# First attention over raw image tokens, the value projection behind it: a conv, attention and expert kernel on eight Trainium2 cores

## Chip, cores and metric

The kernel runs on all 8 cores of one Trainium2 chip. Each core works on 4 of the 32 images and exchanges nothing with the others. The metric is the device time in microseconds of the slowest core, median of several runs.

## The reference

For each image of 128 channels and 32 x 32 pixels (1024 tokens):

```python
h = group_norm(x, gn_w, gn_b)                       # 32 groups of 4 channels, per channel: h = s*x + shift
q, k, v = split(qkv_w @ h + qkv_b)
attn = softmax(q.T @ k * C**-0.5)                   # 1024 x 1024, rows sum to 1
x = x + proj_w @ (v @ attn.T) + proj_b              # first attention, with residual
t = tokens(x)
t = t + cosine_attention(layer_norm(t))             # softmax((xn xn.T)**2) @ x
t = t + shared_expert(layer_norm(t)) + routed_experts(layer_norm(t))   # 8 experts, top 2
```

The output keeps the shape of the input, and everything is float32.

## The kernel before

The four images n = 0 to 3 are in flight together, and each engine's program is one long list of steps whose order is written out by hand. A step waits on semaphores only, so within an engine a late step holds up all behind it. PSUM has three slots of two banks and two accumulators `total[0]` and `total[1]`. The list `USES` gives the slots out in turn (`PLACE`: use i has slot i modulo 3), and `fill` makes a step of TensorE wait until the use three places earlier has been read. `SUMS` orders the uses of the accumulators.

For one image the steps are these. `load_image` (channels on partitions) and `load_tokens` (tokens on partitions, `imageT`) bring the image in twice. `channel_moments`, `group_means`, `group_variance`, `group_rstd` and `group_scale` make the group norm's `gn_scale` and `gn_shift`, `h_exact` makes `h_full`, and `h_high` and `h_lo_half` split it into a high and a low part of type fp32r. `queries` multiplies by a query-key matrix folded from the weights, `query_hi` and `query_lo` read the result, and `scores(n, t)` makes 128 rows of scores in 1.37 us or so of TensorE. `row_max` (VectorE) and `exp0` (ScalarE) follow.

`project_values(n)` (L867) multiplies `h_full` by `vp`, the value weights already folded with the output projection: eight float32 matmuls, read to `values` by `read_values` on ScalarE. `attend(n, t)` (L894) multiplies `values` by the exponentials, and its output has channels on partitions. `read_attended` copies it to SBUF, `turn_attended(n, k)` (L912) transposes a half of it, four tiles at a time, back to tokens on partitions, and `add_attended` divides by the row sums and adds `imageT`, to which `bias_tokens` on GpSimd had added the folded bias row.

The exponentials have to be transposed ahead of `attend`. For image 0 TensorE does it (`turn_weights`, `read_turned`). For images 1 to 3 VectorE transposes 32 x 32 blocks (`transpose_blocks`, L1269) and transfers move the blocks (`move_blocks`, four issues each, 16 such steps an image, most of them on the queue of SP, L347, some on ScalarE's).

The second attention is `turn_cosine`, `gram`, `exp1`, `context_tile` and `add_context`. The experts are `turn_normed2`, `normed2_hi`, `normed2_lo`, `route`, `shared`, `expert(n, k, q)`, `gate_silu`, `gated`. The routing weights take a path of their own: `logits_less_max`, `pick_experts`, `combine_picks` (VectorE), `turn_combine` (TensorE), `read_combine` (ScalarE), `spread_store` to DRAM (L316), `spread_load` back, spread over partitions in four pieces (k, h) of two issues each (L327, L647), then `weigh` on GpSimd (k = 0, L454) or VectorE (k = 1, L1347). `down(n, k, q)` is the last product (L989 the shared part, L993 the routed one), `write_result` adds it and `store_result` stores it.

TensorE's two levels of clock are 1.2 and 2.4 GHz.

Of the kernel before, what the change touches and what calls it, by code (L numbers as in the profile page):

```python
# [31 lines left out]
    ("groups", 0), ("fold_queries", 0), ("fold_values", 0), ("query", 0), ("value", 0), (("scores", 0), 0),  # L32
    (("scores", 1), 0), (("scores", 2), 0), (("turned", 0), 0), (("scores", 3), 0), (("turned", 1), 0),
    (("turned", 2), 0), ("groups", 1), (("turned", 3), 0), (("scores", 4), 0), (("scores", 5), 0), (("scores", 6), 0),
    (("turned", 4), 0), (("scores", 7), 0), (("turned", 5), 0), ("query", 1), (("turned", 6), 0), (("turned", 7), 0),
    (("scores", 0), 1), (("scores", 1), 1), (("scores", 2), 1), (("scores", 3), 1), ("attended", 0),
    (("scores", 4), 1), ("value", 1), (("scores", 5), 1), ("groups", 2), (("scores", 6), 1), (("scores", 7), 1),
    ("cosine", 0), ("query", 2), (("gram", 0), 0), (("scores", 0), 2), (("scores", 1), 2), (("scores", 2), 2),
    (("gram", 1), 0), (("scores", 3), 2), (("gram", 2), 0), (("scores", 4), 2), (("gram", 3), 0), ("attended", 1),
    (("scores", 5), 2), (("gram", 4), 0), ("value", 2), (("gram", 5), 0), (("gram", 6), 0), (("scores", 6), 2),  # L40
    (("scores", 7), 2), ("groups", 3), (("gram", 7), 0), ("query", 3), ("normed2", 0), ("cosine", 1), ("router", 0),
    ("shared", 0), ("combine", 0), ("attended", 2), (("expert", 0, 0), 0), (("expert", 0, 1), 0),
    (("expert", 0, 2), 0), (("expert", 0, 3), 0), (("expert", 1, 0), 0), ("value", 3), (("expert", 1, 1), 0),
    (("expert", 1, 2), 0), (("gram", 0), 1), (("expert", 1, 3), 0), (("scores", 0), 3), (("scores", 1), 3),
    (("scores", 2), 3), (("gram", 1), 1), (("scores", 3), 3), (("gram", 2), 1), (("gram", 3), 1), (("gram", 4), 1),
    (("scores", 4), 3), (("gram", 5), 1), (("scores", 5), 3), (("gram", 6), 1), (("scores", 6), 3),
    (("scores", 7), 3), (("gram", 7), 1), ("cosine", 2), ("normed2", 1), ("router", 1), ("shared", 1), ("combine", 1),
    ("attended", 3), (("expert", 0, 0), 1), (("expert", 0, 1), 1), (("expert", 0, 2), 1), (("expert", 0, 3), 1),
    (("expert", 1, 0), 1), (("gram", 0), 2), (("expert", 1, 1), 1), (("gram", 1), 2), (("expert", 1, 2), 1),
    (("expert", 1, 3), 1), (("gram", 2), 2), (("gram", 3), 2), (("gram", 4), 2), (("gram", 5), 2), (("gram", 6), 2),  # L50
    (("gram", 7), 2), ("cosine", 3), (("gram", 0), 3), (("gram", 1), 3), (("gram", 2), 3), (("gram", 3), 3),
    (("gram", 4), 3), ("normed2", 2), (("gram", 5), 3), ("router", 2), (("gram", 6), 3), (("gram", 7), 3),
    ("shared", 2), (("expert", 0, 0), 2), ("combine", 2), (("expert", 0, 1), 2), (("expert", 0, 2), 2),
    (("expert", 0, 3), 2), (("expert", 1, 0), 2), (("expert", 1, 1), 2), (("expert", 1, 2), 2), (("expert", 1, 3), 2),
    ("normed2", 3), ("router", 3), ("shared", 3), ("combine", 3), (("expert", 0, 0), 3), (("expert", 0, 1), 3),
    (("expert", 0, 2), 3), (("expert", 0, 3), 3), (("expert", 1, 0), 3), (("expert", 1, 1), 3), (("expert", 1, 2), 3),
# [15 lines left out]
def build(nc, x, x_tokens, gn_w, gn_b, qkv_w, qkv_b, proj_w, proj_b, router, s_gate, s_up, s_down, w_gate, w_up, w_down,  # L72
          scratch, out):
    ctx = ExitStack()
    with ctx:
# [48 lines left out]
        values = sb("values", [P, T, C])  # L124
        attended = sb("attended", [P, N])
        imageT = sb("imageT", [P, T, C])
# [77 lines left out]
        tokens_loaded = sem("tokens_loaded")  # L204
# [12 lines left out]
        attended_turned = sem("attended_turned")  # L217
# [60 lines left out]
        def _(eng):  # L278
# [18 lines left out]
            def load_tokens(n):  # L297
                if n > 0:
                    slot, before = place(n - 1, "attended")
                    eng.wait_ge(slot_read[slot], before + 1)  # L300
                eng.dma_start(imageT[:, :, :], x_tokens[n]).then_inc(tokens_loaded, 16)
# [50 lines left out]
            load_tokens(0)  # L352
            load_image(1)
            load_experts()
            load_image(2)
            move_blocks(1, 0, 1)
            move_blocks(1, 0, 0)
            move_blocks(1, 0, 3)
            move_blocks(1, 1, 0)
            move_blocks(1, 1, 2)  # L360
            move_blocks(1, 1, 1)
            move_blocks(1, 2, 2)
            move_blocks(1, 2, 3)
            move_blocks(1, 2, 0)
            load_image(3)
            move_blocks(1, 3, 0)
            move_blocks(1, 3, 3)
            move_blocks(1, 3, 2)
            load_tokens(1)
            move_blocks(2, 0, 1)  # L370
            move_blocks(2, 0, 0)
            move_blocks(2, 0, 3)
            move_blocks(2, 0, 2)
            load_tokens(2)
            move_blocks(2, 1, 0)
            move_blocks(2, 1, 2)
            move_blocks(2, 1, 1)
            move_blocks(2, 1, 3)
            move_blocks(2, 2, 2)
            move_blocks(2, 3, 2)  # L380
            move_blocks(2, 2, 1)
            move_blocks(2, 3, 1)
            move_blocks(2, 3, 0)
            move_blocks(2, 3, 3)
            spread_store(0)
            spread_load(0, 0, 0)
# [1426 lines left out]
```

## Time and profile before

| | |
|---|---|
| time, median of 3 runs | 359.12 us (358.77 to 359.19) |
| span of the profiled execution, slowest core | 355.6 us |
| spans of the eight cores | 354.6 to 355.6 us |
| time around the span, if the profiled execution took the median | 3.5 us |
| busy: TensorE matmul, weight load, VectorE, ScalarE, GpSimd | 97%, 87%, 64%, 51%, 17% |
| granted TensorE clock, mean of the span, by core | 0.990 to 0.995 of full |

The span runs from a core's first to its last instruction. The profiled execution's own time was not measured apart from its span, so the difference of the two medians, 359.12 - 355.6, stands for what lies around it. Busy times are from the hardware profiler. Matmuls overlap in the pipeline, so a matmul's listed duration is longer than the pace at which the next one follows; the pace is seen in the chain of waits.

### The profile page before, as it was taken

What the parts mean: (1) busy time and instruction counts of PE and PEld (TensorE: products, weight loads), DVE (VectorE), ACT (ScalarE), POOL (GpSimd) and SP (SyncE); (2) the same over time, 40 slices, a digit from 0 to 9 for tenths busy, and PEclk for the clock granted to TensorE, in tenths of its full rate; (3) what the DMA queues carried; (4) which work ended last, traced back from release to release, by engine and by line L of the source; (5) the groups of instructions that cost most, each with busy time, mean ns of one, the idle gap of its engine ahead of it and who ended that gap; (6) DMA issues with size and microseconds to landing.
All of it is one profiled execution on the core that took longest, in us unless ns stands there. A gap on an engine that the chain in (4) does not pass through costs nothing.

```text
span 355.6 us, 6187 instructions; the slowest of 8 cores (354.6 to 355.6 us)
## 1 busy us (share of the span) xinstructions
PE 343.2 (97%) x2301; PEld 308.8 (87%) x2301; DVE 226.8 (64%) x593; ACT 180.0 (51%) x260; POOL 59.2 (17%) x56
## 2 busy tenths in 40 slices
PE   5799999999999999999999999999999999999996
PEld 4679989788898999888899999888899999888785
DVE  2576489988896886757748286645632635578543
ACT  1466762465776515336785312349865767234320
POOL 2300000330205410025120010031300100250050
PEclk9899999999999999999999998999999999999999
DMA  5320105565555352081154535052100000730281
GB/s 148 103 63 2 62 1 132 120 131 132 131 117 130 71 125 45 8 212 24 41 153 91 118 70 125 6 155 83 60 2 0 3 0 2 154 85 31 45 220 65
DMA packets 27630, 29.02 MB, mean 82 GB/s; under 512 B 7184, under 2 KB 20944, under 8 KB 27600
## 3 DMA queue, kind: packets, MB, share of 16 engines
q1 hardware_dynamic: 22912, 24.10, 27.8%
q10 hardware_dynamic: 4688, 4.53, 5.0%
q8 instruction: 18, 0.29, 0.4%
q14 instruction: 12, 0.10, 0.1%
HBM read 13.80 MB, written 2.23 MB: 45 GB/s over the span
## 4 chain that ended last, share of the span: by engine, by line
PE 86%; SPq 4%; DVE 3%; DMA 3%; ACT 2%; issue 1%; ACTq 1%; DVEq 0%
PE total L939 16%; PE total L894 13%; PE slot L820 8%; PE slot L821 8%; PE total L993 8%; PE slot L823 8%; PE slot L814 5%; PE slot L816 5%; PE slot L815 5%; SPq L347 4%; PE total L989 2%; DMA proj_b_rows<-in_L_conv_proj_b 2%; PE slot L904 2%; PE slot L961 1%; PE slot L963 1%; PE slot L867 1%
## 5 line engine op out<-in xcount | busy, mean ns | idle before, releaser
L894 PE MATMUL total<-e0T,values 128*128 128x128 f32 x512 | 62.9, 280 | 1.0 <-ACT values L534 0.5
L894 PEld LDWEIGHTS total<-e0T,values 128*128 128x128 f32 x512 | 61.2, 195 | 2.8 <-issue 0.8
L939 PEld LDWEIGHTS total<-x,e 128*128 128x128 f32 x512 | 59.7, 192 | 1.1
L939 PE MATMUL total<-x,e 128*128 128x128 f32 x512 | 60.2, 275 | 0.0
L1261 DVE TENSOR_REDUCE negmax<-slot 128x1 f32<-128x1024 f32 x32 | 38.9, 1221 | 18.9 <-PE slot L823 18.2
L554 ACT ACTIVATE e<-slot,negmax 128x1024 f32<-128x1024 f32 x32 | 35.6, 1113 | 25.3 <-DVE negmax L1261 16.0
L578 ACT ACTIVATE e<-slot 128x1024 f32<-128x1024 f32 x32 | 32.6, 1018 | 22.0 <-PE slot L823 21.0
L604 ACT ACTIVATE silu<-slot 128x512 f32<-128x512 f32 x32 | 19.2, 599 | 38.1 <-PE slot L816 35.9
L454 POOL TENSOR_TENSOR e0T<-e0T 128x512 f32<-128x512 f32 x16 | 21.4, 1359 | 101.2 <-DMA e0T<-combine_scratch 100.9
L580 ACT ACTIVATE e<-e 128x1024 f32<-128x1024 f32 x32 | 33.9, 1060 | 0.9
L1340 DVE TENSOR_TENSOR e0T<-silu,slot 128x512 f32<-128x512 f32 x32 | 21.9, 684 | 19.0 <-ACT silu L604 18.8
L1269 DVE STREAM_TRANSPOSE blocks<-e 128x1024 f32<-128x1024 f32 x24 | 29.5, 1233 | 5.3 <-DMA e0T<-blocks 4.2
L993 PE MATMUL total<-routed_down,e0T 128*128 128x128 f32 x256 | 32.4, 278 | 0.0
L993 PEld LDWEIGHTS total<-routed_down,e0T 128*128 128x128 f32 x256 | 30.6, 191 | 1.6
L820 PE MATMUL slot<-h_hi,u_hi 128*128 128x512 f32 x64 | 26.5, 415 | 1.1 <-DVE u_lo L1327 0.7
L821 PE MATMUL slot<-h_lo,u_hi 128*128 128x512 f32 x64 | 25.1, 392 | 0.0
L481 POOL TENSOR_TENSOR ln_pow<-ln_base,exponents 128x16 f32<-128x16 f32 x4 | 11.6, 2909 | 52.0 <-DVE ln_base L1504 52.0
L820 PE MATMUL slot<-cos_hi 128*128 128x512 f32 x48 | 20.0, 418 | 0.0
L823 PE MATMUL slot<-h_hi,u_lo 128*128 128x512 f32 x64 | 19.8, 391 | 0.0
L821 PE MATMUL slot<-cos_lo,cos_hi 128*128 128x512 f32 x48 | 18.8, 393 | 0.0
L461 POOL TENSOR_TENSOR imageT<-imageT,vp_bias_rows 128x1024 f32<-128x1024 f32 x4 | 9.6, 2396 | 44.9 <-DMA imageT<-in_x_tokens 41.4
L1302 DVE SCALAR_TENSOR_TENSOR tokens<-total,e_rrows,tokens 128x128 f32<-128x128 f32 x32 | 8.7, 343 | 12.0 <-PE total L939 12.0
(175 smaller groups left out, 594.5 us busy)
## 6 DMA issues: line engine op xcount, KB each, us to landing
e0T<-blocks SPq DMA_DIRECT2D x160, 64.0 KB, 2.0
e0T<-combine_scratch SPq DMA_DIRECT2D x24, 256.0 KB, 6.5
image<-in_x SPq DMA_DIRECT2D x8, 256.0 KB, 3.9
imageT<-in_x_tokens SPq DMA_DIRECT2D x4, 512.0 KB, 4.5
e0T<-blocks ACTq DMA_DIRECT2D x32, 64.0 KB, 2.1
out<-tokens SPq DMA_DIRECT2D x8, 256.0 KB, 2.0
e0T<-combine_scratch ACTq DMA_DIRECT2D x8, 256.0 KB, 4.6
e<-in_L_ffn_W_gate SPq DMA_DIRECT2D x1, 256.0 KB, 4.4
```

The lines of the kernel that those rows point to most:

```text
L554: eng.activation(e0[:, t % 2, :], whole(slot), ACT.Exp, bias=negmax[:, t:t + 1], accum_out=den[:, t:t + 1]).then_inc(slot_read[slot], 1)
L578: eng.activation(e1[:, t, :], whole(slot), ACT.Square).then_inc(slot_read[slot], 1)
L580: eng.activation(e1[:, t, :], e1[:, t, :], ACT.Exp, accum_out=e1_rows[:, n % 2, t:t + 1])\
L820: eng.matmul(slots[slot][:, k, :], a_hi, b_hi[:, cols(k)], start=True, stop=False)
L821: eng.matmul(slots[slot][:, k, :], a_hi, b_lo[:, cols(k)], start=False, stop=False)
L823: last = eng.matmul(slots[slot][:, k, :], a_lo, b_hi[:, cols(k)], start=False, stop=True)
L894: last = eng.matmul(total[k][:, tile(j)].rearrange("p (a j) -> p a j", a=QUADS), values[:, m, :], exps[:, m], start=(m == 0), stop=(m == T ...
L939: last = eng.matmul(total[k][:, tile(j)], e1[:, t, tile(i)], x1[n % 2][:, t, :], start=(t == 0 and j == 0), stop=(t == T - 1 and j == TK - ...
L993: last = eng.matmul(total[k][:, tile(j)], hidden[:, q, tile(k * TK + j)], routed_down[:, q, :], start=False, stop=(q == Q - 1 and j == TK ...
L1261: eng.tensor_reduce(negmax[:, t:t + 1], whole(slot), AX.X, ALU.max, negate=True).then_inc(max_done, 1)
L1269: eng.transpose(blocks[:, pair % 2, :, half, :].rearrange("p c (m j) -> p m c j", j=32), e0[:, t % 2, :].rearrange("p (m c i) -> p m c i", ...
L1340: eng.tensor_tensor(hidden[:, q, cols(k)], silu[:, slot, :], slots[slot][:, 1, :], ALU.mult)\
```

## The change

- `attend` sums the raw tokens `imageT` in place of `values`. `project_values`, `read_values` and the tile `values` go.
- `turn_attended` becomes `project_attended`: the four transposes of a half become four float32 matmuls of the attended channels by `vp_scaled[n]`, which is `vp` with each row multiplied by the group norm's scale (`scale_values`, ScalarE). This works since the softmax rows sum to 1 after the division and h = scale * x + shift.
- The shift's part is one row: `project_shift(n)`, one matmul of `gn_shift` by `vp`, and `read_shift(n)` on VectorE, which adds the bias row. `bias_tokens` adds it to the tokens into a new tile `skip`.
- `imageT` has two buffers. `load_tokens(0)` is issued behind the expert weights, the others earlier than before (n = 3 at another place among the moves).
- The orders of all engines, `USES` and the transfers' orders are written anew.
- The DMA scratch is given as 1024 bytes.

```diff
-            def project_values(n):
+            def project_shift(n):
+                eng.wait_ge(gn_step, GN_STEPS * (n + 1))
...
-                for t in range(T):
-                    last = eng.matmul(slots[slot][:, t // TK, tile(t % TK)], h_full[:, tile(t)], vp[:, :],
-                                      start=True, stop=True)
-                last.then_inc(slot_filled[slot], 1)
+                slot = fill(n, "shift")
+                eng.matmul(slots[slot][:, 0, 0:C], gn_shift[:, 0:1].broadcast_to([P, P]), vp[:, :], start=True, stop=True)\
+                   .then_inc(slot_filled[slot], 1)
...
-                    last = eng.matmul(total[k][:, tile(j)]..., values[:, m, :], exps[:, m],
+                    last = eng.matmul(total[k][:, tile(j)]..., imageT[n % 2][:, m, :], exps[:, m],
...
-            def turn_attended(n, k):
+            def project_attended(n, k):
+                if k == 0:
+                    eng.wait_ge(vp_scaled_done, n + 1)
...
-                    last = eng.transpose(slots[slot][:, k, tile(j)], attended[:, tile(t)], ident[:, :])
+                    last = eng.matmul(slots[slot][:, k, tile(j)], attended[:, tile(t)], vp_scaled[:, n, :],
+                                      start=True, stop=True)
...
+            def scale_values(n):
+                eng.wait_ge(gn_step, GN_STEPS * (n + 1))
...
+                eng.activation(vp_scaled[:, n, :], vp[:, :], ACT.Copy, scale=gn_scale[:, 0:1]).then_inc(vp_scaled_done, 1)
...
+            def read_shift(n):
+                slot, before = place(n, "shift")
+                eng.wait_ge(slot_filled[slot], before + 1)
+                if n > 0:
+                    eng.wait_ge(tokens_biased, n)
+                eng.tensor_tensor(shift_rows[:, :], slots[slot][:, 0, 0:C], vp_bias_rows[:, :], ALU.add)\
+                   .then_inc(slot_read[slot], 1)
...
             def load_tokens(n):
-                if n > 0:
-                    slot, before = place(n - 1, "attended")
-                    eng.wait_ge(slot_read[slot], before + 1)
+                if n > 1:
+                    eng.wait_ge(total_filled[K - 1], SUM_PLACE["attended", n - 2] + 1)
+                    eng.wait_ge(tokens_biased, n - 1)
```

Of the orders, these parts matter below (steps as the lists name them, `-` before and `+` after):

```diff
 TensorE, start
-            group_means(0), fold_queries(), fold_values(), warm_up(2), warm_up(1), queries(0), project_values(0)
+            fold_queries(), group_means(0), warm_up(2), fold_values(), warm_up(1), queries(0), project_shift(0)
 VectorE, start and image 1
-            group_scale(0), folded_queries_lo()
+            folded_queries_lo(), group_scale(0)
-            row_max(1, 0), row_max(1, 1), row_max(1, 2), transpose_blocks(1, 0), divide(0, 1), transpose_blocks(1, 1)
+            row_max(1, 0), row_max(1, 1), transpose_blocks(1, 0), transpose_blocks(1, 1), row_max(1, 2), row_max(1, 3)
 SP
-            load_image(0), load_group(), load_tokens(0), load_image(1), load_experts(), load_image(2), move_blocks(1, 0, 1)
+            load_image(0), load_group(), load_image(1), load_experts(), load_tokens(0), load_image(2), move_blocks(1, 0, 1), load_tokens(1)
-            spread_load(3, 0, 0), (3, 0, 1), (3, 1, 0), (3, 1, 1), store_result(2, 1)
+            spread_load(3, 0, 0), (3, 0, 1), store_result(2, 1), spread_load(3, 1, 0), (3, 1, 1)
 TensorE and ScalarE, routing weights of image 0
-            attend(2, 7), turn_combine(0), turn_attended(2, 0), expert(0, 0, 0), turn_attended(2, 1)
+            attend(2, 7), project_attended(2, 0), project_attended(2, 1), turn_combine(0), expert(0, 0, 0)
-            read_combine(0), gate_silu(0, 0, 0)
+            gate_silu(0, 0, 0), read_combine(0)
 TensorE, the routes of images 1 and 3, and the end
-            turn_normed2(1), attend(3, 4), route(1), attend(3, 5)
+            turn_normed2(1), attend(3, 4), attend(3, 5), route(1)
-            turn_normed2(3), down(2, 0, 1), down(2, 0, 2), route(3), down(2, 0, 3)
+            turn_normed2(3), down(2, 0, 1), down(2, 0, 2), down(2, 0, 3), route(3)
-            expert(3, 1, 2), down(3, 0, 0), expert(3, 1, 3), down(3, 0, 1), (3, 0, 2), (3, 0, 3), down(3, 1, 0) to (3, 1, 3)
+            expert(3, 1, 3), down(3, 0, 0), (3, 1, 0), (3, 0, 1), (3, 1, 1), (3, 0, 2), (3, 0, 3), (3, 1, 2), (3, 1, 3)
```

## Rows read from the trace of the kernel before

**Rows 1.** The page: span, and busy time by engine.

```profile
span 355.6 us, 6187 instructions; the slowest of 8 cores (354.6 to 355.6 us)
PE 343.2 (97%) x2301; PEld 308.8 (87%) x2301; DVE 226.8 (64%) x593; ACT 180.0 (51%) x260; POOL 59.2 (17%) x56
```

**Rows 2.** Chain of waits: start us, us, what; the pace of TensorE.

```profile
97.49 0.44 PE slot L912 x4
...
102.94 1.79 PE slot L867 x16
```

**Rows 3.** Timeline of the start: start us, us, engine, line, operation, [idle before <-releaser].

```profile
10.54 0.28 DVE L1231 SCALAR_TENSOR_TENSOR qk_lo<-slot,qk_hi 128x128 fp32r<-128x128 f32 x1
...
14.70 1.95 PE L867 MATMUL slot<-vp,h_full 128*128 128x128 f32 x16
...
16.05 1.28 DVE L1327 SCALAR_TENSOR_TENSOR u_lo<-slot,qk_bias,u_hi 128x1024 fp32r<-128x1024 f32 x1 [2.67 <-ACT u_hi L620]
...
17.39 0.50 PE L820 MATMUL slot<-h_hi,u_hi 128*128 128x512 f32 x1 [0.74 <-DVE u_lo L1327]
...
18.96 2.00 SPq L280 DMA_DIRECT2D routed_down<-in_L_ffn_W_down  x4
```

**Rows 4.** The page's DMA issues: KB each, median us to landing.

```profile
imageT<-in_x_tokens SPq DMA_DIRECT2D x4, 512.0 KB, 4.5
```

**Rows 5.** Timeline at the first block moves of image 1.

```profile
51.48 1.21 DVE L1269 STREAM_TRANSPOSE blocks<-e 128x1024 f32<-128x1024 f32 x1
...
59.71 17.55 SPq L347 DMA_DIRECT2D e0T<-blocks  x27
...
79.08 2.02 PE L894 MATMUL total<-e0T,values 128*128 128x128 f32 x16 [0.40 <-DMA e0T<-blocks]
```

**Rows 6.** Timeline of the routing weights of image 0.

```profile
145.85 0.51 SPq L316 DMA_DIRECT2D combine_scratch<-combineT  x1
...
149.34 5.26 SPq L327 DMA_DIRECT2D e0T<-combine_scratch  x8
...
151.74 0.60 ACT L604 ACTIVATE silu<-slot 128x512 f32<-128x512 f32 x1 [0.80 <-PE slot L816]
...
155.58 2.54 POOL L454 TENSOR_TENSOR e0T<-e0T 128x512 f32<-128x512 f32 x2 [25.51 <-DMA e0T<-combine_scratch]
...
157.62 1.16 PE L989 MATMUL total<-shared_down,shared_hidden 64*128 64x128 f32 x8
```

**Rows 7.** Waits: engine, line, released by: us in total, times, longest.

```profile
PE slot L961 <- DVE x_lo L1321: 1.2, 2, 0.6
...
PEld slot L814 <- DVE tokens L1289: 0.6, 2, 0.3
```

**Rows 8.** Core 0 by stretch: us, TensorE busy (instructions), granted clock, DMA share, GB/s.

```profile
213.00:219.00 6.00, 5.41 (x48) 0.99 0.71 177
219.00:226.00 7.00, 7.00 (x45) 0.77 0.07 15
```

**Rows 9.** The same columns on core 2.

```profile
219.00:226.00 7.00, 7.00 (x58) 1.00 0.15 32
```

**Rows 10.** Timeline of core 2 ahead of the last context tiles of image 0.

```profile
117.50 1.25 DVE L1269 STREAM_TRANSPOSE blocks<-e 128x1024 f32<-128x1024 f32 x1 [2.37 <-DMA e0T<-blocks]
...
122.72 1.49 PE L939 MATMUL total<-x,e 128*128 128x128 f32 x11 [0.72 <-ACT e L580]
```

**Rows 11.** Timeline of the end of core 0.

```profile
331.12 0.48 SPq L316 DMA_DIRECT2D combine_scratch<-combineT  x1
...
332.94 5.82 SPq L327 DMA_DIRECT2D e0T<-combine_scratch  x8
...
345.29 1.29 DVE L1347 TENSOR_TENSOR e0T<-e0T 128x512 f32<-128x512 f32 x2 [2.61 <-DMA e0T<-combine_scratch]
...
348.07 1.29 DVE L1347 TENSOR_TENSOR e0T<-e0T 128x512 f32<-128x512 f32 x2 [0.89 <-DMA e0T<-combine_scratch]
...
352.46 0.69 DVE L1353 TENSOR_TENSOR tokens<-total,tokens 128x512 f32<-128x512 f32 x1 [2.50 <-PE total L993]
```

More of the change, by code:

```diff
@@ L504, in _ @@
             ln2_powers(0)
-            for i in range(0, 4):
+            bias_tokens(3)
+            for i in range(0, 3):
                 weigh(0, 0, i)
             ln1_powers(2)
-            bias_tokens(3)
+            weigh(0, 0, 3)
             ln2_powers(1)
@@ L514, in _ @@
             weigh(2, 0, 0)
-            weigh(2, 0, 1)
             ln2_powers(3)
-            weigh(2, 0, 2)
-            weigh(2, 0, 3)
+            for i in range(1, 4):
+                weigh(2, 0, i)
             for i in range(0, 4):
@@ L668, in _ @@
             query_hi(0)
-            read_values(0)
+            scale_values(0)
             for i in range(0, 3):
@@ L773, in _ @@
             gate_silu(1, 1, 3)
-            for i in range(2, 7):
+            for i in range(2, 8):
                 exp1(2, i)
@@ L1075, in _ @@
             scores(2, 7)
+            group_means(3)
             context_tile(0, 2)
-            group_means(3)
             context_tile(0, 3)
+            gram(0, 7)
             context_tile(0, 4)
-            gram(0, 7)
-            for i in range(5, 8):
-                context_tile(0, i)
+            context_tile(0, 5)
+            project_shift(3)
+            context_tile(0, 6)
+            context_tile(0, 7)
             queries(3)
@@ L1148, in _ @@
             attend(3, 7)
+            project_attended(3, 0)
             turn_combine(1)
-            turn_attended(3, 0)
-            expert(1, 0, 0)
-            turn_attended(3, 1)
-            for i in range(1, 4):
+            project_attended(3, 1)
+            for i in range(0, 4):
                 expert(1, 0, i)
+            gram(2, 0)
             expert(1, 1, 0)
-            gram(2, 0)
             expert(1, 1, 1)
@@ L1192, in _ @@
             gram(3, 7)
+            context_tile(3, 3)
             shared(2)
-            context_tile(3, 3)
+            turn_combine(2)
             expert(2, 0, 0)
-            context_tile(3, 4)
-            turn_combine(2)
-            for i in range(5, 8):
+            for i in range(4, 8):
                 context_tile(3, i)
@@ L1562, in _ @@
             query_lo(0)
-            for i in range(0, 3):
+            read_shift(0)
+            for i in range(0, 4):
                 row_max(0, i)
             channel_moments(1)
-            row_max(0, 3)
             group_variance(1)
@@ L1776, in _ @@
                 gated(3, 1, i)
-            weigh(3, 1, 0)
-            weigh(3, 1, 1)
+            for i in range(0, 3):
+                weigh(3, 1, i)
             gated(3, 1, 3)
-            weigh(3, 1, 2)
             weigh(3, 1, 3)
```

475 lines of the change are left out of this document (243 added, 232 removed).

## The prediction

> **What bounds the kernel now.** I read the page first: TensorE is busy 97% of a 355.6 us span, and nothing else is above 64% of it outside the weight loads that run under the matmuls [rows 1]. The chain of waits then says at what pace TensorE works. Four transposes of `turn_attended` take 0.44 us, 0.11 us each, and the sixteen records of `project_values` take 1.79 us; eight matmuls leave sixteen records, so one float32 matmul of 128 x 128 costs two paces, 0.22 us [rows 2]. So a microsecond taken from TensorE is a microsecond of time, except where something else ends last. The timelines, by stretch, show four such places:
> - The start: TensorE ends the value matmuls at 16.65 and waits 0.74 us for `query_lo` [rows 3].
> - Image 1's moves: SP issues 27 transfers without a break from 59.71 to 77.26, 0.65 us each, and `attend(1, 4)` at 79.08 waits for the last of them to land [rows 5].
> - The two routes: `route` waits 0.6 us twice for `normed2_lo` [rows 7]. Behind the first of these, core 0's granted clock falls: its mean is 0.77 from 219 to 226 us, 45 instructions where core 2, at full clock, does 58 [rows 8, 9]. A mean of 0.77 over 7 us between the levels 1.2 and 2.4 GHz is 3.2 us at 1.2, which lose 1.6 us of work. Core 2 instead lost time before: VectorE's `transpose_blocks` waited 2.37 us for block moves, and `context_tile` then 0.72 us for its exponential [rows 10].
> - The end: the routing weights of image 3 are stored at 331.12, spread from 332.94, and VectorE's last two waits for them end at 345.29 and 348.07; the last `write_result` starts at 352.46 [rows 11].
>
> **The change, part by part.** *Work of TensorE.* Gone are 4 x 1.79 = 7.14 us of value matmuls. The 32 transposes (4 x 0.89 = 3.57 us) become 32 matmuls (4 x 1.79 = 7.14), so 0.89 more an image, 3.57 in all. `project_shift` adds one matmul, 0.22 us, four times: 0.89. `attend` keeps its matmuls, form and count. The net is -2.68 us [rows 2]. The Trainium skill (TensorE: Matmul & The Clock Gate, Terms) says that its transpose mode makes a float32 transpose four times faster. Taken from the transpose's 0.89 an image, a projection would be 3.57, and the four together 7.1 us dearer than I sum; the row of this kernel's own float32 matmuls says twice, and the sum goes by it.
>
> *Image 0's part of this is worth nothing.* Its value matmuls lie from 14.70 to 16.65 under `query_hi` and `query_lo`, which end at 17.33 and release `scores(0, 0)` at 17.39 [rows 3]. The projection's 0.89 is paid later in full. In its place comes an idle TensorE of some 2.4 us, a rival below. `folded_queries_lo` (0.28 us at 10.54) moves ahead of `group_scale`, into the wait for GpSimd's power, and `h_exact` behind it starts earlier: +0.2 us.
>
> *The tokens of image 0.* `load_tokens(0)` now stands behind the expert weights, whose last issues end at 20.96 [rows 3]. With 4.5 us to landing [rows 4] they are there at 25.5; `attend(0, 0)` is due at about 26. No cost, or up to 1 us if the weights ahead of it hold it up. `bias_tokens(0)` waits for them too, with `group_rstd(1)` behind it on GpSimd, due only at 29. No cost.
>
> *Up to image 1's moves.* TensorE wins 1.79 (values) and pays 0.89 (projection of image 0) and 2 x 0.22 (shifts), 0.45 in all, by `attend(1, 4)`. SP must allow it. Its run begins when `transpose_blocks(1, 1)` is done, 52.7 [rows 5]. The new VectorE order takes `row_max(1, 2)` from ahead of it, 1.2 us, while `read_shift` (0.28) and the later scores take about 0.4 back. `load_tokens(1)` adds one issue to the run (0.65). SP is left 0.2 to 0.3 ahead: I count +0.25, and the remaining 0.2 of TensorE's gain ends in the same wait. Between nothing and 0.45.
>
> *Images 1 to 2, 79 to 133 us.* Values 1.79 less projection 0.89 less shift 0.22: +0.68. VectorE has `read_shift` more; SP loses a `load_tokens` ahead of image 2's second pair of moves, the place where core 2 waited [rows 10], so that wait should go there as the clock's fall goes on core 0.
>
> *133 to 170 us.* Values of image 3 less projection of image 2: +0.9. In both expert stages a weight load of `expert` waits 0.3 us for `add_attended` [rows 7]; with both projections ahead of the experts this is over: +0.5. Against it stands the routing path of image 0. `turn_combine(0)` comes behind two projections (1.79 us), and `read_combine` behind the first `gate_silu`: one expert 1.40 (0.80 idle and 0.60 busy between silus) and the silu 0.60 [rows 6]. The store is some 3.4 us later against its image's `attend`. Before, the first piece landed 9.7 us after the store's issue and `weigh` ran from 155.58; TensorE was at `down` at 157.62, its routed part 1.1 later [rows 6]. So the slack was 158.7 less the first `weigh`'s end, 156.9: 1.8 us. Now TensorE comes there 0.5 later (projections +0.9, `gram(1, 0)` +1.4, values -1.8), which makes 2.3 against 3.4: a wait of 1.1, and up to 0.5 at the next `weigh` of 1.27. If the store takes the 1.8 us seen at the end [rows 11] and not 3.5, there is none. Between 0 and 1.6; I take -1.2, near the row of the same place.
>
> *170 to 300 us.* Projection of image 3: -0.89. `attend(3, 5)` goes ahead of `route(1)` and covers its wait: +0.6 [rows 7]. Then the stretch before and in the route is denser and the clock should hold: +1.6 on core 0 [rows 8], nothing at least. `down(2, 0, 3)` covers `route(3)` in the same way.
>
> *The end.* By before's clock the routing weights of image 3 leave at the same place within 0.2: VectorE's picks decide. `store_result(2, 1)` now stands ahead of the last two pieces: 256 KB more where eight of 256 KB take some 10 us, +1.2. The piece that releases `weigh(3, 1, 0)` lands at 346.5, and 0.69 later `down(3, 1, 0)` may run. This step now stands second in the row of the last eight, and TensorE, which would be there at 344.7, waits 2.4 us for it. Seven routed steps of 0.89 follow: 353.4 against 352.46, -1.0. Without the store's effect it is 352.2, +0.25. I take -0.7. The waits removed at `route(3)` and at the first expert of image 3 are lost in this: they only make TensorE wait longer.
>
> Sum: 0.2 + 0.25 + 0.68 + 0.9 + 0.5 - 1.2 - 0.89 + 0.6 + 1.6 - 0.7 = 1.94 us. The span is 355.6 and 3.5 us lie around it, which I hold fixed: 359.12 - 1.94 = 357.2 us.
>
> What I cost at nothing: `scale_values` and the lost `read_values` (ScalarE, 51% busy), `bias_tokens` into `skip`, the second buffer, the scratch size.
>
> **The rivals.**
> - *A fall of the clock stays, or comes at a new place: 358.8.* Between `queries(0)` and `scores(0, 0)` TensorE had 1.95 us of value matmuls and now has 0.22 [rows 3]. On core 0 the fall followed a stretch with 0.6 us of waiting and the narrow matmuls of a route [rows 7, 8]; an idle of 2.4 us is longer. It costs 1.6 us as there, since at half clock the scores fall behind VectorE. Or the route's narrow matmuls do it alone. Against it: two of the four routes had no wait [rows 7], and core 0's fall came at one that had. The Trainium skill (TensorE: Matmul & The Clock Gate, "Why this matters for your kernels") warns of idle gaps between bursts of matmuls, after which the clock is half. By that rule the removed value matmuls had a use; the sum then is 1.94 - 1.6 = 0.3.
> - *Slower: the last transfers, 360.2.* SP's queue is in order and the end hangs on it. If the stores of image 2 push the last piece's landing out further, each microsecond is one of time. Forecast is a landing at 349.3 by before's clock; from 351.2 on nothing is won, and at 352.3, 4.2 later than before, the time is 360.2. For it: the path is already the last one in [rows 11]. Against: SP's stores are small and the transfers run at a steady pace.
> - *All of it: 355.3.* Neither `down(0, 0, 0)` nor the end waits, and the sum is 1.94 + 1.2 + 0.7 = 3.8. Against: both transfers do start later.
> - *No change, 359.0.* SP's issue run and VectorE, not TensorE, pace images 1 and 2, and new orders only move the waits; then only the start and the routes are won and the end eats them.
>
> **How the numbers follow.** Forecast 0.38, a clock fall 0.30, slower end 0.14, all of it 0.10, no change 0.08. About 0.2% (0.7 us) is what a measurement of this kernel can tell from no change. Faster by more: 0.36 + 0.10 + 0.3 of the clock case (0.09) = 0.55, rounded 0.56. Within: 0.02 + 0.16 + 0.08 = 0.26. Slower: 0.14 + 0.04 = 0.18. The range reaches from the all-of-it case, 355.4, to near the slow one, 359.8; it leaves out most of the slow case and a little below. The forecast's own range is 356.2 to 358.3, from the bounds of the two transfer waits.
>
> **What the changed profile would show.** TensorE busy 2.7 us less. `scores(0, 0)` at about 17.2, idle ahead of it near 2.4. `attend(1, 4)` at about 78.6, still released by a transfer. `store` of image 0's routing weights some 3 us later against `attend(2, 7)` and a wait for GpSimd's `weigh` at the first `down`. No wait at `route(1)` and `route(3)`, clock 1.00 there. In the end a TensorE wait of about 2 us between the first `down` of each half. The prediction is wrong if the clock falls early, if `attend(0, 0)` waits for its tokens, or if VectorE's new order holds slots.

## The result, and the profile after

The changed kernel takes 367.84 us (median of three runs, 365.81 to 368.43; a fourth took 369.14), the kernel before 359.12 beside it: a ratio of 1.0223 (95% interval 1.0182 to 1.0263), slower. Forecast were 357.2 us and a range of 355.4 to 359.8. (In some runs one die shows a lower clock than the other and the time is longer, as in the fourth run here: such runs are left out of every time and ratio below, and where a set or a profile has no other, only the cores of its undisturbed die are read.)

The cores tell the first thing. Before, all eight took 354.6 to 355.6 us. After, they lie 9 us apart, and the time of the kernel is that of the slowest. Spans and mean granted clock of the changed kernel, three of eight cores:

```profile
core 1: 355.2 us, clock 0.995
...
core 5: 356.0 us, clock 0.995
core 6: 364.1 us, clock 0.975
```

The page of the changed kernel, slowest core (core 6): span, and busy time by engine (answers to [rows 1]):

```profile
span 364.1 us, 6152 instructions; the slowest of 8 cores (355.2 to 364.1 us)
...
PE 345.5 (95%) x2277; PEld 308.2 (85%) x2277; DVE 231.5 (64%) x597; ACT 176.9 (49%) x260; POOL 57.4 (16%) x56
```

All cores run the same orders, so whatever makes core 6 slower than core 1 happens by timing. TensorE's waits on core 6, longest first (engine, line, released by: us in total, times, longest):

```profile
PE slot L825 <- DVE e0T L1362: 3.4, 1, 3.4
PE total L1014 <- POOL group_mean L451: 3.3, 1, 3.3
PE slot L825 <- DVE h_lo L1498: 2.4, 1, 2.4
PE slot L831 <- DVE u_lo L1349: 2.1, 1, 2.1
PE total L1006 <- DVE e0T L1369: 1.0, 1, 1.0
PE total L903 <- DMA e0T<-blocks: 0.9, 1, 0.9
```

The second (3.3) is in both kernels, and the last (0.9) is the wait for image 1's block moves, which the kernel before has too (0.40 us on its core 0). The other four lie in three places.

**The start.** TensorE idles 2.44 us ahead of `queries(0)`, and once more ahead of `scores(0, 0)`. Timeline of core 6, TensorE alone:

```profile
12.08 0.76 PE L825 MATMUL slot<-h_hi,qk_hi 128*128 128x512 f32 x1 [2.44 <-DVE h_lo L1498]
...
14.77 0.63 PE L878 MATMUL slot<-vp,gn_shift 128*128 128x128 f32 x2
17.50 0.80 PE L831 MATMUL slot<-h_hi,u_hi 128*128 128x512 f32 x1 [2.10 <-DVE u_lo L1349]
```

A matmul of 512 columns takes 0.76 or 0.80 us here as shown, where core 1 at full clock shows 0.47 and 0.50 for the same two. By stretch (us, TensorE busy, granted clock, DMA share, GB/s), core 6:

```profile
12.00:16.00 4.00, 3.32 (x8) 0.50 0.41 138
16.00:20.00 4.00, 2.50 (x6) 0.50 0.64 146
```

and core 1, with the same waits (2.45 and 2.31 us):

```profile
15.84 0.50 PE L831 MATMUL slot<-h_hi,u_hi 128*128 128x512 f32 x1 [2.31 <-DVE u_lo L1349]
...
16.00:20.00 4.00, 4.00 (x18) 1.00 0.77 166
```

The kernel before loses its clock at the start too, on seven of eight cores, but between 9 and 15 us and no later, behind waits of 1.1 to 2.2 us for the projection's bias (`proj_b_rows`); core 3, with 0.37 us, keeps it. Core 0 of the kernel before:

```profile
12.00:14.00 2.00, 2.00 (x8) 0.50 0.00 0
```

From 16 to 24 us, under the first scores, all eight of its cores have 1.00. So what the change adds is not a first fall but falls that last longer or come later: on core 6 the clock is at half from about 11 to 21 us, on seven of eight cores it is at half in some part of the stretch from 12 to 24, and only core 1 keeps it.

**The stretch before image 3's route.** TensorE waits at `expert(2, 1, 3)` for the slot that VectorE's `gated(2, 1, 0)` (L1362) still holds. VectorE is late with it because `normalise2(3)` takes 5.0 us where it took 2.14. The same instructions on core 1, VectorE, GpSimd and TensorE of the changed kernel:

```profile
310.31 5.04 DVE L1504 TENSOR_SCALAR normed<-tokens,ln_negmean,ln_rstd 128x128 f32<-128x128 f32 x8 [0.62 <-POOL ln_rstd L496]
...
308.64 1.64 POOL L496 TENSOR_TENSOR ln_rstd<-ln_base,exponents 128x8 f32<-128x8 f32 x1 [2.04 <-DVE ln_base L1557]
310.24 3.75 POOL L459 TENSOR_TENSOR e0T<-e0T 128x512 f32<-128x512 f32 x3
...
316.00 0.50 PE L825 MATMUL slot<-x_hi,gate_hi 128*128 128x512 f32 x1 [1.60 <-DVE e0T L1362]
```

and on core 1 of the kernel before, where GpSimd is idle from 311.8 to 314.8:

```profile
311.88 2.14 DVE L1482 TENSOR_SCALAR normed<-tokens,ln_negmean,ln_rstd 128x128 f32<-128x128 f32 x8
...
310.18 1.64 POOL L488 TENSOR_TENSOR ln_rstd<-ln_base,exponents 128x8 f32<-128x8 f32 x1 [1.71 <-DVE ln_base L1535]
314.80 2.79 POOL L454 TENSOR_TENSOR e0T<-e0T 128x512 f32<-128x512 f32 x2 [2.98 <-DMA e0T<-combine_scratch]
```

GpSimd's three `weigh` take 3.75 us, 1.25 each, with VectorE beside them; it is VectorE that gives way. On core 6, taken one by one, VectorE's first three instructions of the eight take as long as one `weigh` each, where alone one follows the other every 0.27 us (2.14 by 8):

```profile
316.49 1.28 DVE L1504 TENSOR_SCALAR normed<-tokens,ln_negmean,ln_rstd 128x128 f32<-128x128 f32 x1 [2.46 <-POOL ln_rstd L496]
317.69 1.31 DVE L1504 TENSOR_SCALAR normed<-tokens,ln_negmean,ln_rstd 128x128 f32<-128x128 f32 x1
318.92 1.30 DVE L1504 TENSOR_SCALAR normed<-tokens,ln_negmean,ln_rstd 128x128 f32<-128x128 f32 x1
```

The change puts one `weigh` of image 2 more behind `ln2_powers(3)`, whose result starts `normalise2(3)`: three stand there now, two before. And it issues `spread_load(2, 0, 1)`, the load of the piece that the last two need, ahead of ScalarE's silus. In the kernel before these two had to wait for that piece until 314.80, when `normalise2(3)` was done; now the three run beside it. The Trainium skill (SBUF — State Buffer, "Who interferes with whom") says that VectorE and GpSimd share a pair of ports, which an operation of VectorE like this one can take, and that whichever engine issues first holds them for its whole instruction while the other blocks. These rows agree with that in their lengths: each of VectorE's first three instructions takes about one whole `weigh` (1.28, 1.31 and 1.30 us against 1.25). That it is the ports, no run here shows by itself.

Core 6 waits 3.43 us and not 1.60 because the first `weigh(2, 0, 0)`, ahead of `ln2_powers(3)` in GpSimd's queue, got its piece late, so that VectorE waited 2.46 us for `ln_rstd` (row above). Behind the wait the clock falls, and once more behind the narrow matmuls of the route. Core 6 by stretch:

```profile
322.00:324.00 2.00, 1.85 (x4) 0.50 0.00 0
...
326.00:328.00 2.00, 2.00 (x20) 1.00 0.00 0
...
332.00:334.00 2.00, 2.00 (x10) 0.56 0.00 0
```

**The end.** Core 3 of the changed kernel, TensorE and VectorE: `down(3, 1, 0)` waits for VectorE's `weigh`, which waits for its piece of the routing weights.

```profile
347.63 1.16 PE L1002 MATMUL total<-shared_down,shared_hidden 64*128 64x128 f32 x8
350.96 5.24 PE L1006 MATMUL total<-routed_down,e0T 128*128 128x128 f32 x32 [2.17 <-DVE e0T L1369]
...
350.21 1.29 DVE L1369 TENSOR_TENSOR e0T<-e0T 128x512 f32<-128x512 f32 x2 [4.72 <-DMA e0T<-combine_scratch]
```

Four cores wait there (0.32, 0.68, 1.01 and 2.17 us), and only on core 3 does the clock fall behind the wait (0.63 from 350 to 352 us). Nor does it fall on every core at the other places. Core 1 kept it at the start and lost it once, near 326 us; cores 6 and 7 lost it three times.

### The profile page after: what moved, and what is told of

It is laid out like the page before. It is cut to its first block, busy times and chain, and to the rows that moved or that the text cites. A ratio compares the mean times of both kernels' runs of the same rounds, so it can differ in the third digit from the quotient of the medians.

```text
span 364.1 us, 6152 instructions; the slowest of 8 cores (355.2 to 364.1 us)
## 1 busy us (share of the span) xinstructions
PE 345.5 (95%) x2277; PEld 308.2 (85%) x2277; DVE 231.5 (64%) x597; ACT 176.9 (49%) x260; POOL 57.4 (16%) x56
## 4 chain that ended last, share of the span: by engine, by line
PE 58%; DVE 13%; issue 7%; DMA 6%; SPq 6%; POOL 4%; ACT 3%; ACTq 2%; DVEq 0%; POOLq 0%
PE total L952 10%; PE total L903 9%; PE slot L831 6%; PE total L1006 6%; PE slot L832 6%; PE slot L834 6%; SPq L351 4%; DMA e0T<-combine_scratch 4%; PE slot L825 2%; PE slot L827 2%; PE slot L826 2%; DVE normed L1504 2%; PE slot L914 2%; DVE blocks L1291 2%; POOL ln_pow L489 2%
## 5 line engine op out<-in xcount | busy, mean ns | idle before, releaser
L903 PE MATMUL total<-e0T,imageT 128*128 128x128 f32 x512 | 61.2, 276 | 1.0 <-DMA e0T<-blocks 0.9
L903 PEld LDWEIGHTS total<-e0T,imageT 128*128 128x128 f32 x512 | 59.4, 192 | 2.6 <-DMA e0T<-blocks 1.4
L1362 DVE TENSOR_TENSOR e0T<-silu,slot 128x512 f32<-128x512 f32 x32 | 21.7, 683 | 24.6 <-ACT silu L613 24.5
L459 POOL TENSOR_TENSOR e0T<-e0T 128x512 f32<-128x512 f32 x16 | 20.2, 1279 | 93.0 <-DMA e0T<-combine_scratch 93.0
L831 PE MATMUL slot<-h_hi,u_hi 128*128 128x512 f32 x64 | 27.7, 433 | 2.4 <-DVE u_lo L1349 2.1
L832 PE MATMUL slot<-h_lo,u_hi 128*128 128x512 f32 x64 | 25.9, 405 | 0.0
L543 ACT ACTIVATE x_hi<-slot 128x1024 fp32r<-128x1024 f32 x4 | 4.1, 1025 | 29.3 <-PE slot L963 29.3
L825 PE MATMUL slot<-x_hi,gate_hi 128*128 128x512 f32 x32 | 14.2, 445 | 3.9 <-DVE e0T L1362 3.4
```

The costliest lines, as they stand in the source:

```text
L831: eng.matmul(slots[slot][:, k, :], a_hi, b_hi[:, cols(k)], start=True, stop=False)
L832: eng.matmul(slots[slot][:, k, :], a_hi, b_lo[:, cols(k)], start=False, stop=False)
L903: last = eng.matmul(total[k][:, tile(j)].rearrange("p (a j) -> p a j", a=QUADS), imageT[n % 2][:, m, :], exps[:, m], start=(m == 0), stop= ...
L1362: eng.tensor_tensor(hidden[:, q, cols(k)], silu[:, slot, :], slots[slot][:, 1, :], ALU.mult)\
```

## The experiments

Each experiment's time is the median of its runs, and its ratio is to runs of the kernel before on the same chip.

**1. One repair at a time.** The held `weigh`, on GpSimd:

```
             weigh(2, 0, 0)
             ln2_powers(3)
+            eng.wait_ge(normed2_done, K * 4)
             for i in range(1, 4):
```

> The changed kernel with one wait more: GpSimd holds its last three weigh of image 2 until normalise2(3) is done. Theory A, VectorE's normalise2(3) is slowed by the GpSimd work beside it: it takes 2.1 us instead of 5.0, TensorE's wait of 1.6 to 3.4 us ahead of expert(2, 1, 3) goes, and the time falls by 1.6 us at least and by up to 1.7 more where the fall of the clock behind that wait goes too: 363 to 366.5 against 368.1. Rival B, the length of normalise2(3) has another cause, or the wait only moves to the routing weights at the end: the row stays near 5.0, or the time stays within 0.7 of 368.

Measured: 363.5 us, ratio 1.0116 (1.0059 to 1.0173), against 1.0223 for the changed kernel. VectorE and GpSimd on core 1:

```profile
312.64 2.14 DVE L1505 TENSOR_SCALAR normed<-tokens,ln_negmean,ln_rstd 128x128 f32<-128x128 f32 x8 [0.62 <-POOL ln_rstd L496]
...
314.87 4.65 POOL L459 TENSOR_TENSOR e0T<-e0T 128x512 f32<-128x512 f32 x3 [2.26 <-DVE normed L1505]
```

The row is 2.14 again: theory A holds for the row, and the time is inside its range.

The filled start, on TensorE (the second with both edits):

```
-            warm_up(1)
+            warm_up(9)
             queries(0)
             project_shift(0)
+            warm_up(8)
```

> The changed kernel with sixteen matmuls on constants more, eight in each of the two waits at the start of TensorE (ahead of queries(0) and of scores(0, 0)); they compute nothing that is used. Theory C, the idle 2.1 to 2.4 us ahead of scores(0, 0) costs the clock: the stretch from 12 to 24 us is at 1.00 on most cores, scores(0, 0) starts at about 15.8 on all, and the slowest core gains 1.5 to 2 us: 366 to 366.6. Rival D, the spread between cores (355 to 364 us) comes from the stretch near 320 to 336 us: the start improves and the slowest core gains under 0.7 us.

> The changed kernel with both edits, the held weigh of image 2 and the sixteen matmuls on constants at the start. If A and C both hold they add up: 361.5 to 364.5. If the clock falls elsewhere instead (in the route of image 3), it is no better than the held weigh alone.

Measured with the filled start alone: 363.43 to 368.67 us, ratio 1.0179 (1.0006 to 1.0353), and with the held `weigh` 363.93, ratio 1.0127 (1.0082 to 1.0172). No core's clock falls between 12 and 24 us in either. Core 0 of the kernel with both:

```profile
12.00:16.00 4.00, 4.00 (x30) 1.00 0.35 106
16.00:20.00 4.00, 3.48 (x21) 1.00 0.78 174
```

Yet the slowest core wins nothing: it waits at other places. With both edits core 2 (362.7 us) waits 1.14 us for the tokens at `attend(0, 0)`, 1.82 at image 0's `down` and 2.58 at the end, while core 7, with 0.34 at the first and nothing at the others, ends at 352.4. While several waits are open on some cores each, closing one hardly shows; theory C could be priced only with the others closed (part 4).

**2. The algebra in the orders of before, and one step of the change in the kernel before.** The first keeps every order and the slots of before:

```
-            project_values(0)
+            project_shift(0)
...
-            turn_attended(0, 0)
+            project_attended(0, 0)
...
-            read_values(0)
+            scale_values(0)
```

> The new algebra (tokens summed by the first attention, the projection behind it) in the orders of the kernel before: every engine's order and the order of the PSUM slots are before's, the shift's read stands where the values' read stood, and only the loads of the tokens stand as in the changed kernel. Theory E, the algebra wins what TensorE saves (2.7 us less work) and the new orders lose: 356.5 to 358.5, below the kernel before. Rival F, the algebra itself costs (the idle 2.3 us at the start and its clock): 359 to 362. Rival G, it is as slow as the changed kernel: 366 or more, the orders are innocent.

The one run that can be compared took 362.6 us, with cores at 356.6 to 360.9. Core 2, TensorE:

```profile
16.73 0.74 PE L828 MATMUL slot<-h_hi,u_hi 128*128 128x512 f32 x1 [2.30 <-DVE u_lo L1345]
...
63.33 0.50 PE L828 MATMUL slot<-h_hi,u_hi 128*128 128x512 f32 x1 [1.43 <-DVE tokens L1307]
```

The clock was 0.60 from 16 to 20 us there, and it fell between 16 and 24 us on all eight cores. So F rather than E, if 0.6 us above F's range: the algebra alone opens the wait at the start. It opens the second one too, on all eight cores: the next scores wait 1.4 us until `add_attended` (L1307) has freed their slot, where the kernel before had the 1.79 us of `project_values(1)` to do. Both are places from which value matmuls were taken. One run gives no interval.

The second moves one `weigh` and a load in the kernel before, so that three `weigh` stand behind `ln2_powers(3)` as in the change:

```
             weigh(2, 0, 0)
-            weigh(2, 0, 1)
             ln2_powers(3)
+            weigh(2, 0, 1)
...
             read_combine(2)
+            spread_load(2, 0, 1)
```

> The kernel before with one thing of the change: image 2's first GpSimd weigh stands alone ahead of ln2_powers(3) and the other three behind it, and ScalarE issues spread_load(2, 0, 1) ahead of its silus, so that all pieces are there. Theory A: GpSimd weighs while VectorE does normalise2(3), whose row goes from 2.1 to about 5.0 us, TensorE waits 1 to 3 us at expert(2, 1, 3), and the time is 1.5 to 5 us above the kernel before. Rival: VectorE has room in the orders of before, the row grows and the time stays within 0.7.

Measured: 362.55 and 363.5 us, ratio 1.0102 (1.0036 to 1.0169). Core 0, VectorE, GpSimd and TensorE:

```profile
317.34 5.04 DVE L1482 TENSOR_SCALAR normed<-tokens,ln_negmean,ln_rstd 128x128 f32<-128x128 f32 x8 [0.62 <-POOL ln_rstd L488]
...
317.27 3.75 POOL L454 TENSOR_TENSOR e0T<-e0T 128x512 f32<-128x512 f32 x3
...
322.44 1.97 PE L950 MATMUL slot<-ident,normed 128*128 128x128 f32 x8 [2.27 <-DVE normed L1482]
```

TensorE waits one step earlier than in the changed kernel, at `turn_normed2(3)`, 2.3 to 4.1 us on the four cores of the undisturbed die. These two edits of order, without the algebra, make the kernel before some 3.7 us slower (0.0102 of 359); which of the two does it alone was not run.

**3. Repairs added up.** Each of these three keeps the edits of the one ahead of it, the first those of part 1:

```
-            spread_store(3)
             store_result(2, 0)
+            spread_store(3)
             spread_load(3, 0, 0)
             spread_load(3, 0, 1)
-            store_result(2, 1)
             spread_load(3, 1, 0)
             spread_load(3, 1, 1)
+            store_result(2, 1)
```

with the eight `down` of image 3 half by half;

> The held weigh and the filled start, and the end's order as before: store_result(2, 1) behind the last spread loads, store_result(2, 0) ahead of spread_store(3), the eight down of image 3 half by half. Theory H: the 256 KB of the store and the early place of down(3, 1, 0) make TensorE's wait of 2.2 to 3.4 us near 350 us, with a fall of the clock behind it; without them 360 to 362 against 363.9. Rival: the routing weights themselves come later than in before (image 3's picks end 1.7 us later), and the wait only moves to a later down: 363 to 364.5.

then `load_tokens(0)` ahead of `load_image(1)`;

> As the one with the end's old order, and load_tokens(0) ahead of load_image(1) as in the kernel before. Theory J: attend(0, 0) no longer waits (0.3 to 1.1 us on the cores where the start is fast); 0.3 to 1 us less than the one without. Rival: the 512 KB ahead of image 1's pixels and the expert weights hold up group_means(1), which then costs as much.

then image 0's routing path as before:

```
+            turn_combine(0)
             project_attended(2, 0)
             project_attended(2, 1)
-            turn_combine(0)
...
+            read_combine(0)
             gate_silu(0, 0, 0)
-            read_combine(0)
```

> As the one with the early tokens, and image 0's routing path as before: turn_combine(0) ahead of both projections, read_combine(0) ahead of the first silu. My step said that the change makes TensorE wait 1.2 us for GpSimd's weigh at image 0's first down (0.4 to 2.3 us are seen on six of eight cores, none on the others). If so, the wait goes and the slowest core gains up to 1.2 us: 358 to 360. Rival: the wait was slack that another wait takes over: no difference.

Measured, in this order. With the old end: 361.5 us, ratio 1.0043 (1.0013 to 1.0072). With the early tokens: 359.62 in the one run that can be compared, while four cores of its profile start `attend(0, 0)` without a wait. With the routing path: a ratio of 1.0017 (0.9962 to 1.0073), four runs at 358.08 to 359.53 and two at 363.2 and 363.3. H holds; for the other two steps the times are too scattered.

**4. All repairs, and each of the three undone.** New here: `load_tokens(1)` stands behind `load_experts()`, no longer inside the run of block moves.

> All the repairs together: held weigh of image 2, filled start, the end's old order, load_tokens(0) early, image 0's routing path as before, and new here load_tokens(1) issued behind the expert weights instead of inside the run of image 1's block moves. Theory: TensorE has 2.7 us less work than in the kernel before and the waits that the new orders opened are closed, so the time is 356.5 to 358.5 and below the kernel before by 1 to 2 us. Rival: other waits that the new orders keep (0.4 us at five places, 0.6 to 1.0 us near 70 us) eat the gain: 358.5 to 360.

> The one with all repairs, but without the held weigh: GpSimd's three weigh of image 2 run beside normalise2(3) again. By theory A the row of normalise2(3) is 5.0 us again and the time 2 to 5 us above the one with all repairs. Rival: with the other waits gone there is slack for it, under 1 us.

> The one with all repairs, but without the sixteen matmuls on constants: TensorE idles 2 us ahead of queries(0) or scores(0, 0) again. By theory C the clock falls between 12 and 24 us on most cores and costs 1.5 to 2 us on each: 1 to 2 us above the one with all repairs. Rival: image 1's block moves near 70 us take up the loss, under 0.7 us.

> The one with all repairs, but with the changed kernel's end: store_result(2, 1) ahead of the last spread loads and the down of both halves alternating. By theory H TensorE waits some 2 us near 350 us, with a fall of the clock on some cores: 1.5 to 3 us above the one with all repairs. Rival: the wait came from image 3's late picks, which the held weigh has mended: under 0.7 us.

All four shared their runs of the kernel before (358.95 us).

| kernel | us | ratio, 95% interval |
|---|---|---|
| all repairs | 358.03 | 0.9975 (0.9954 to 0.9996) |
| `weigh` not held | 362.02 | 1.0084 (1.0056 to 1.0112) |
| start not filled | 360.80 | 1.0042 (1.0015 to 1.0068) |
| the changed kernel's end | 362.02 | 1.0091 (1.0058 to 1.0125) |

With all repairs, the cores lie within 4 us, and half of them are below 354.5:

```profile
core 0: 356.6 us, clock 0.990
...
core 2: 354.3 us, clock 1.000
...
core 7: 352.8 us, clock 1.000
```

Undone singly, the three cost 4.0, 2.8 and 4.0 us by the medians, 10.8 together; between the changed kernel and the repaired one lie 367.8 - 358.0 = 9.8. By the ratios it is 0.0109 + 0.0067 + 0.0116 = 0.0292 against 0.0248. The held `weigh` is worth what was expected, the other two more than the 1 to 2 and the 1.5 to 3 us expected. So the three can carry the whole loss, within what the runs scatter. They need not add up, since the time is that of the slowest of eight cores, and the repaired kernel holds three smaller repairs besides (the early tokens, their place ahead of the block moves, and image 0's routing path), of which only the last was undone (part 5). The repaired kernel beats both others, the kernel before by 0.9 us, with an interval that ends just short of no difference.

The price of the start belongs to a start that differs a little from the changed kernel's: in the kernel with the start not filled, TensorE waits 0.9 to 1.8 us ahead of `queries(0)` on six cores, and ahead of that up to 2.2 us for `proj_b_rows`. The clock falls between 10 and 24 us on seven of its eight cores, as in the changed kernel; with all repairs on one.

**5. Inside the end and the start.** Two kernels with one half of the end's change each, in the repaired one:

> The one with all repairs, and of the changed kernel's end only SyncE's order: store_result(2, 0) behind spread_store(3) and store_result(2, 1) ahead of the last two spread loads; the down stay half by half. If the stores are the cause, TensorE waits near 350 us and the time is 1.5 us or more above 358.0; if the place of down(3, 1, 0) is, it stays within 0.7.

> The one with all repairs, and of the changed kernel's end only TensorE's order: down(3, 1, 0) stands second in the row of image 3's down, and the halves alternate; the stores stay behind the loads. If the place of down(3, 1, 0) is the cause, TensorE waits 1 to 2.5 us for it and the time is 1.5 us or more above 358.0; if the stores are, it stays within 0.7. My prediction's step (landing of the last piece held up by 1.2 us, wait of 2.4) needs both.

Only four cores of each can be read, and there is no ratio. They end at 353.7 to 357.1 and at 352.0 to 356.9 us, those of the repaired kernel at 352.8 to 355.3. None of the eight waits over 0.3 us at a `down` of image 3. Core 6 with the early `down(3, 1, 0)` alone, VectorE's `weigh` in wait for the pieces and TensorE:

```profile
343.08 0.69 DVE L1371 TENSOR_TENSOR e0T<-e0T 128x512 f32<-128x512 f32 x1 [0.47 <-DMA e0T<-combine_scratch]
...
343.17 6.52 PE L1007 MATMUL total<-routed_down,e0T 128*128 128x128 f32 x56
```

and core 6 with both halves (the fourth kernel of part 4):

```profile
346.74 2.03 DVE L1371 TENSOR_TENSOR e0T<-e0T 128x512 f32<-128x512 f32 x3 [5.45 <-DMA e0T<-combine_scratch]
...
347.49 4.71 PE L1007 MATMUL total<-routed_down,e0T 128*128 128x128 f32 x26 [2.89 <-DVE e0T L1371]
```

The wait needs both: the stores make the pieces late, and the early `down` needs them early. That either half costs nothing in time is not shown: the slowest of the four cores ends 1.8 and 1.6 us above that of the repaired kernel, in one execution each. With both, the four cores that waited 1.66 us or more, and lost the clock behind it (0, 2, 5, 6), ended at 357.4 to 359.5, the others at 351.7 to 354.5.

The last two kernels fill only the wait ahead of `scores(0, 0)`, or bring back the late routing path of image 0. Each was run twice, since of the first time only four cores can be read (354.7 to 357.4 and 355.1 to 359.1 us):

> The one with all repairs, with the filling matmuls ahead of scores(0, 0) alone; the eight ahead of queries(0) are gone. If the place of the removed value matmuls is what costs the clock, it stays within 0.7 us of 358.0 (the start is then much like that of the kernel before); if the wait ahead of queries(0), which the earlier start of the queries and the missing cover make, does it, 0.7 to 2.9 us more.

> The kernel with the filling matmuls ahead of scores(0, 0) alone, a second time. The first time, the cores that can be compared had the clock at about 0.57 from 12 to 16 us, all four, and no fall behind it: I now expect 1 to 2 us above 358.0, so that the wait ahead of queries(0) costs a fall of its own; the rival, that only the place of the removed value matmuls matters, expects under 0.7.

> The one with all repairs, but image 0's routing path as in the changed kernel: turn_combine(0) behind both projections, read_combine(0) behind the first silu. My step priced it at 1.2 us, between nothing and 1.6. By that theory 0.7 to 1.6 us above 358.0, with waits at image 0's down near 160 us; the rival, that this wait is hidden by later ones, gives under 0.5.

> The kernel with image 0's routing path as in the changed kernel, a second time. The first time, three of four comparable cores waited 0.3 to 1.2 us in all at image 0's down: my step's 1.2 us would be 359.2, the rival that later waits hide it under 358.5.

Second runs: 359.06 us, ratio 0.9992 (0.9961 to 1.0023), and 360.0, ratio 1.0017 (0.9982 to 1.0051); the repaired kernel has 0.9975. The first filling kernel, core 4, by stretch:

```profile
12.00:16.00 4.00, 3.68 (x12) 0.57 0.41 134
16.00:20.00 4.00, 3.77 (x24) 1.00 0.75 167
```

The clock falls ahead of `scores(0, 0)` and is back for them. By the ratios, leaving the first wait open costs 0.6 us and both 2.4 us, so most of the price is that of the removed cover ahead of the scores, but the intervals overlap, and by its time of 359.06 the filling kernel lies 1.0 us above 358.03: the expectation and its rival are not told apart. The routing path costs 1.5 us by the ratios (0.0042 of 359), with waits of 0.2 to 0.7 us each at image 0's `down`; it too lies inside the intervals.

## Why the prediction was wrong, step by step

- *Net work of TensorE, -2.68, as a gain in time.* The work is less, the gain is not there. `expert(2, 0, 1)` stands behind the same steps of TensorE in both kernels, all first attentions among them. On core 1, the only one that kept its clock at the start, it begins at the same time; the kernel before, then the changed one:

```profile
303.35 0.48 PE L814 MATMUL slot<-x_hi,gate_hi 128*128 128x512 f32 x1
...
303.34 0.50 PE L825 MATMUL slot<-x_hi,gate_hi 128*128 128x512 f32 x1
```

Up to there TensorE's listed waits sum to 10.48 us against 6.89 before, so it worked 3.6 us less: the 2.68, and something for the fall of the clock that core 1 of the kernel before had near 12 us. The waits took all of it. Without its clock term the sum had 1.04 us to win by this place, and 2.64 on core 0, on which it was made; core 0 is 1.82 us behind there (307.76 against 305.94). So the sum had failed before the dearest step came: it priced no wait ahead of `queries(0)` (2.1 to 2.5 us) and took the one ahead of `scores(0, 0)` for harmless.
- *The start, +0.2, with 2.4 us idle ahead of `scores(0, 0)` at 17.2.* The wait was there (2.10 to 2.31 us). That it costs the clock was my first rival, at a chance of 0.30 and 1.6 us; it holds, measured 2.8 together with the wait ahead of `queries(0)`, which I had not seen. In the kernel before `fold_values` and the last `warm_up` stand right ahead of `queries(0)`, which then starts without a wait; the change moves `fold_values` forward, and its matmuls had been cover too. Nor had I seen that the kernel before loses its clock at the start already. Choosing the forecast over this rival was the first failed step.
- *The tokens of image 0.* "No cost, or up to 1 us": no wait in the changed kernel, whose start is late; with the start filled and the `weigh` held, 0.2 to 2.0 us on seven of eight cores. Behind the 2.01 us of core 6 its clock falls as well (0.50 from 28 to 30 us), which the step had not priced.
- *Image 1's moves, +0.25.* The wait for block moves came two steps earlier, 1.29 us at `attend(1, 2)` on core 1 and 0.99 on core 0. `attend(1, 4)` ran at 77.47 against 78.08 on core 1, and at 79.50 against 79.08 on core 0, where 78.6 was forecast: a gain near the forecast one only where the clock held at the start.
- *Image 0's routing path, -1.2.* The mechanism was right: core 0 waits 0.79 and 0.56 us for GpSimd's `weigh`, though cores 1, 3 and 6 wait for nothing there. The step costs 1.5 us by the ratios of the last runs, if with wide intervals.
- *The clock at `route(1)`, +1.6.* No core falls there any more (three did before), and `route(1)` and `route(3)` wait for nothing. But the clock falls between 318 and 336 us on six of eight cores, twice on two of them, where it fell on two cores before: what was won at one route was lost around the next.
- *"170 to 300 us" and what follows to the end.* The failed step that weighed most. I priced neither the `weigh` that the diff moves behind `ln2_powers(3)`, nor the load that it issues earlier: the sum has no term for GpSimd's new order from 300 to 330 us. Undone in the repaired kernel, it cost 4.0 us. "VectorE's new order holds slots" stood among the things that would make the prediction wrong, without a price.
- *The end, -0.7.* The mechanism was right, a wait for the piece that `down(3, 1, 0)` needs, made by the stores ahead of the loads: 0.3 to 2.2 us on four cores of the changed kernel, 0.6 to 2.9 on six of the repaired one with this end. Mis-sized: I counted the wait alone, and it measured 4.0 us. On four of eight cores there the clock falls behind the wait, and the slowest core counts.
- *The sum itself.* It was made on core 0. Its cases each have one mishap; on the chip several of them fell, on different cores and not on every one, and the time is the worst of eight.

## What to carry to other kernels

Price work that is taken away as cover, not only as time: where TensorE then waits, ask for the clock behind the wait before the microseconds saved are counted. In a diff that reorders a queue, look at each instruction that now runs beside the other of VectorE and GpSimd, with the durations of both taken alone. In a kernel that ends with the slowest of eight cores, undo suspects one by one from a version in which all of them are repaired; from the slow version one repair can measure nothing. And compare two orders of steps only at a step that has the same work behind it in both.

## What was not expected of the hardware

VectorE's eight 128 x 128 float32 scale-and-shift instructions take 2.14 us alone and 5.04 beside three GpSimd multiplies of 128 x 512, which keep their 1.25 us; three of VectorE's instructions take as long as a whole GpSimd instruction each. And the clock fell behind waits of 1.6 to 2.4 us on some cores and not on others of the same run: core 1 kept 1.00 from 8 to 24 us through the same two waits behind which core 6 had 0.50.
